# FFN gate and value with nodes on partitions, mixes in pairs, next weights split at the start of each unit

### What is the reference?

```python
def layernorm(x):                      # over the last axis
    ...
def last_ffn(x, W_r, W_k, W_v, mu_r, mu_k):          # x already normalised, [1, 1250, 1024]
    x_prev = concatenate([zeros, x[:, :-1, :]], axis=1)
    xr = mu_r * x + (1.0 - mu_r) * x_prev
    xk = mu_k * x + (1.0 - mu_k) * x_prev
    r = sigmoid(xr @ W_r)
    k_act = square(relu(xk @ W_k))
    return r * (k_act @ W_v)

x = x + first_gnn(layernorm(x), ...)
x = x + integer_ffn(layernorm(x), ...)
x = x + second_gnn(layernorm(x), ...)
x = x + last_ffn(layernorm(x), ...)
```

### What was edited?

Gate and value change places on TensorE: 125 nodes of `x` are held still (the output has nodes on partitions) and 512 columns of weights move. A stage has two column halves of four units; a unit brings 256 rows of the weights, and is 5 node tiles x 2 pieces of k x 3 products = 30 matmuls of 512 columns, where a block was 48 of 314 or 312. A column half holds five PSUM banks open over its four units. Product and sum then need no transpose: VectorE multiplies a bank by its gate and adds that to `X`, tile by tile, and the last stores are by node tile. Key blocks keep their form. Weights are split first in each unit on ScalarE, and in most units the mixes, now two at a time, wait on ScalarE until GpSimd has made the low part of the next weights. The loads of the gate's and the value's weights gather four pieces of 1 KB a partition; the splits write them in the order that the units read.

```diff
-MIX_AT = {5: (0, 1, 2, 3), 6: (4, 5, 6), 7: (7,)}
-STORES = [(0, 4), (4, 6), (6, 8)]
+UNITS = KD // 2
+KEY_MIX_AT = {2: 0, 4: 2, 5: 4, 6: 6}
+GATE_MIX_AT = {5: 0, 6: 2}
+LATE_MIX_AT = {0: 4, 1: 6}
+R_BANKS = [[(2, 3, 4, 5, 6), (7, 0, 1, 2, 3)], [(6, 7, 2, 3, 4), (5, 0, 1, 6, 7)]]
+V_BANKS = [[(4, 5, 0, 1, 2), (3, 4, 5, 0, 1)], [(4, 5, 6, 7, 0), (1, 2, 3, 4, 5)]]
+STORES = [(0, 2), (2, 4), (4, 5)]
...
-        def gate_bank(half, d, g, n):
-            return bank((4 if half == 0 and d < 2 else 0) + 2 * (d % 2) + g, n, 128)
-        def gate_at(d):
-            return (d + KD // 2) % KD
-        def weights(half, d):
-            return 2 if (half, d) == (0, 2) else d % 2
-        assert o_mixed + HP + 2 * HN <= o_w[0] and o_w[0] + D <= o_a
+        def weights(i):
+            return 2 if i == 2 else i % 2
+        def split_view(w):
+            return w.rearrange("p (j d m) -> p d j m", j=2, d=UNITS)
+        def raw_view(w):
+            return w.rearrange("p (d j m) -> p d j m", j=2, d=UNITS)
...
+            half, j = divmod(i, BLOCKS)
+            stage, u = divmod(j, KD)
+            if stage == 1:
+                return k_mm, 2 * (half * KD + u + 1)
+            c, last = divmod(u, UNITS)
+            if last == UNITS - 1:
+                return (r_mm, v_mm)[stage // 2], (2 * half + c + 1) * HT
+            return unit_mm, (4 * half + stage + c) * (UNITS - 1) + last + 1
...
+            def load_unit(i):
+                stage, u = divmod(i % BLOCKS, KD)
+                if stage == 1:
+                    sp.dma_start(w_raw[i % 2][:], W_ffn[i % BLOCKS]).then_inc(ld_block[i % 2], 16)
+                else:
+                    c, k = divmod(u, UNITS)
+                    d = stage * KD + c * UNITS
+                    sp.dma_start(w_raw[i % 2][:].rearrange("p (d e) -> p d e", d=UNITS),
+                                 W_ffn[d:d + UNITS, :, 256 * k:256 * (k + 1)].rearrange("d p e -> p d e")
+                                 ).then_inc(ld_block[i % 2], 16)
...
-            def store(half, d0, d1):
-                sp.wait_ge(y_out, 2 * (half * KD + d1))
-                nodes, columns = slice(half * HT, (half + 1) * HT), slice(d0 * 128, d1 * 128)
+            def store(half, t0, t1, columns):
+                nodes = slice(half * HT + t0, half * HT + t1)
                 move_rows(sp, out_t[:, nodes, columns], X[:, nodes, columns], stored)
-            load_weights(0, 2)
-            load_weights(1, 0)
-            store(0, 0, KD)
-            for d0, d1 in STORES:
-                store(1, d0, d1)
-            sp.wait_ge(stored, LANDED * (1 + len(STORES)))
+            for i in range(2, HALVES * BLOCKS):
+                sp.wait_ge(w_lo_set, i - 1)
+                load_unit(i)
+            sp.wait_ge(y_out, 2 * HT)
+            store(0, 0, HT, slice(0, D))
+            sp.wait_ge(y_out, 3 * HT)
+            store(1, 0, HT, slice(0, HALF))
+            for t0, t1 in STORES:
+                sp.wait_ge(y_out, 3 * HT + t1)
+                store(1, t0, t1, slice(HALF, D))
+            sp.wait_ge(stored, LANDED * (2 + len(STORES)))
...
                 pool.wait_ge(w_hi_set, i + 1)
-                pool.tensor_tensor(w_lo[b][:], w_raw[raw][:], w_hi[b][:].bitcast(F32),
+                pool.tensor_tensor(split_view(w_lo[b][:]), raw_view(w_raw[raw][:]), split_view(w_hi[b][:].bitcast(F32)),
                                    ALU.subtract).then_inc(w_lo_set, 1)
...
             pool.wait_ge(ln_out, 3 * NT + HT)
-            for i in (2, 3):
-                low_weights(i, i % 2, weights(0, i))
+            low_weights(2, 0, weights(2))
             for t in range(len(STATE_AT), NT):
                 add_state(t)
...
-            def add_back(n):
-                half, d = divmod(n, KD)
-                dve.wait_ge(turned_back, n + 1)
-                col = slice(d * 128, (d + 1) * 128)
-                for t0, cnt, b in ((0, 4, 4), (4, HT - 4, 5)):
-                    xt = X[:, half * HT + t0:half * HT + t0 + cnt, col]
-                    dve.tensor_tensor(xt, xt, bank(b, cnt * 128).rearrange("p (t f) -> p t f", t=cnt),
-                                      ALU.add).then_inc(y_out, 1)
+            def gated(half, c, t):
+                q = (2 * half + c) * HT + t
+                columns = slice(c * HALF, (c + 1) * HALF)
+                dve.wait_ge(gate_set, q + 1)
+                dve.wait_ge(v_mm, q + 1)
+                dve.tensor_tensor(gates[:, t, columns], bank(V_BANKS[half][c][t]), gates[:, t, columns],
+                                  ALU.mult).then_inc(value_set, 1)
+            def add_gated(half, c, t):
+                columns = slice(c * HALF, (c + 1) * HALF)
+                dve.wait_ge(value_set, (2 * half + c) * HT + t + 1)
+                xt = X[:, half * HT + t, columns]
+                dve.tensor_tensor(xt, xt, gates[:, t, columns], ALU.add).then_inc(y_out, 1)
+            def results(half, c):
+                for t in range(HT):
+                    gated(half, c, t)
+                    add_gated(half, c, t)
...
+            def mix_pair(m):
+                mix(m)
+                mix(m + 1)
+                low_mix(m)
+                low_mix(m + 1)
...
-                    for g, (c0, cn) in enumerate(REAL):
-                        dve.wait_ge(block_mm, 2 * (base + 2 * KD + d) + g + 1)
-                        if d == 0:
-                            dve.wait_ge(gate_set, 2 * KD * (half + 1))
-                        if n >= 2:
-                            dve.wait_ge(turned_back, n - 1)
-                        dve.tensor_tensor(prod[n % 2][:, c0:c0 + cn], bank(2 * (d % 2) + g, cn, 128),
-                                          gates[:, gate_at(d), c0:c0 + cn], ALU.mult).then_inc(prod_set, 1)
-                    if d:
-                        add_back(n - 1)
-            add_back(HALVES * KD - 1)
+            for k in range(0, KD, 2):
+                mix_pair(KD + k)
+            squares(0)
+            for u in range(2 * UNITS):
+                if u < HT:
+                    last_norm(HT + u)
+                if u in GATE_MIX_AT:
+                    if GATE_MIX_AT[u] == 0:
+                        dve.wait_ge(act_lo_set, 2 * KD)
+                    mix_pair(2 * KD + GATE_MIX_AT[u])
+                if u % UNITS == UNITS - 1:
+                    results(0, u // UNITS)
+            for k in LATE_MIX_AT.values():
+                mix_pair(2 * KD + k)
+            for k in range(0, KD, 2):
+                mix_pair(3 * KD + k)
+            squares(1)
+            for c in range(2):
+                results(1, c)
...
-                    act.wait_ge(block_mm, 2 * (i - 1))
+                    act.wait_ge(*used(i - 2))
                 act.wait_ge(ld_block[i % 2], 16 * (i // 2 + 1))
-                act.activation(w_hi[2 if i == 2 else i % 2][:], w_raw[i % 2][:], ACT.Copy).then_inc(w_hi_set, 1)
+                act.activation(split_view(w_hi[weights(i)][:]), raw_view(w_raw[i % 2][:]),
+                               ACT.Copy).then_inc(w_hi_set, 1)
...
+            def sigmoids(half, c):
+                for t in range(HT):
+                    q = (2 * half + c) * HT + t
+                    act.wait_ge(r_mm, q + 1)
+                    if half:
+                        act.wait_ge(y_out, c * HT + t + 1)
+                    act.activation(gates[:, t, c * HALF:(c + 1) * HALF], bank(R_BANKS[half][c][t]),
+                                   ACT.Sigmoid).then_inc(gate_set, 1)
...
+            for u in range(2 * UNITS):
+                if u + 1 > 2:
+                    high_weights(u + 1)
+                if u in KEY_MIX_AT:
+                    if KEY_MIX_AT[u] == 0:
+                        act.wait_ge(x3_ready, NT)
+                    else:
+                        act.wait_ge(w_lo_set, u + 2)
+                    mix_pair(KD + KEY_MIX_AT[u])
+                if u % UNITS == UNITS - 1:
+                    sigmoids(0, u // UNITS)
+            activations(0)
...
+            for u in range(2 * UNITS):
+                high_weights(BLOCKS + u + 1)
+                act.wait_ge(w_lo_set, BLOCKS + u + 2)
+                if u in LATE_MIX_AT:
+                    mix_pair(2 * KD + LATE_MIX_AT[u])
+                if u in KEY_MIX_AT:
+                    if KEY_MIX_AT[u] == 0:
+                        act.wait_ge(*used(BLOCKS - 1))
+                    mix_pair(3 * KD + KEY_MIX_AT[u])
+                if u % UNITS == UNITS - 1:
+                    sigmoids(1, u // UNITS)
+            activations(1)
+            for u in range(2 * UNITS - 1):
+                high_weights(BLOCKS + 2 * KD + u + 1)
...
-            def turn_back(n):
-                pe.wait_ge(prod_set, 2 * n + 2)
-                if n:
-                    pe.wait_ge(y_out, 2 * n)
-                for t in range(HT):
-                    last = pe.transpose(bank(4 + t // 4, 128, TN, (t % 4) * 128),
-                                        prod[n % 2][:, t * TN:(t + 1) * TN], ident[:, :])
```

(232 more changed lines are left out.)

### What did one profiled run look like?

One profiled execution on the slowest core, in us unless ns is written; L12 is line 12 of the kernel. 1 busy time (PEld: TensorE's weight loads), 2 busy tenths in 40 slices (PEclk: granted clock), 3 DMA queues, 4 the chain that ended last, 5 costly groups with the idle time before them and its releaser, 6 DMA issues.

```text
span 1151.5 us, 17002 instructions
## 1 busy us (share of the span) xinstructions
PE 1114.1 (97%) x5812; PEld 872.7 (76%) x5812; DVE 737.2 (64%) x1469; ACT 538.8 (47%) x1038; POOL 428.0 (37%) x394
## 2 busy tenths in 40 slices
PE   5999999999998999999999999999999999999997
PEld 3666555655576655578778777778999998999997
DVE  6888877867679877765884867757432347432222
ACT  8766666713058501344544645637533334533310
POOL 2133333392167011254444453662433323333331
PEclk9999999999999999999999999999999999999999
DMA  9100101062043200010000000000122221222234
GB/s 240 54 1 1 36 1 38 25 175 54 4 143 126 101 1 1 19 55 1 1 19 1 1 1 1 14 24 19 55 78 84 65 67 55 79 84 76 73 99 154
DMA packets 20576, 61.13 MB, mean 53 GB/s; under 512 B 2638, under 2 KB 6287, under 8 KB 20503
## 3 DMA queue, kind: packets, MB, share of 16 engines
q1 hardware_dynamic: 20503, 60.18, 17.6%
HBM read 55.06 MB, written 5.12 MB: 52 GB/s over the span
## 4 chain that ended last, share of the span: by engine, by line
PE 71%; issue 15%; DVE 8%; POOL 3%; ACT 3%; DMA 0%; DVEq 0%; SPq 0%; POOLq 0%; ACTq 0%
PE ps L1679 21%; PE ps L1730 14%; PE ps L1544 7%; PE ps L1598 6%; PE ps L1478 5%; PE ps L1462 4%; PE ps L1490 3%; PE ps L1497 3%; PE ps L1589 3%; POOL w_lo L563 3%; PE ps L1575 1%; DVE arena_high L621 1%; PE ps L1464 1%; PE ps L1451 1%; DVE st L603 1%
## 5 line engine op out<-in xcount | busy, mean ns | idle before, releaser
L1730 PE MATMUL ps<-x_hi,w_hi 128*128 128x314 f32 (+1 forms) x736 | 227.8, 310 | 2.7 <-POOL w_lo L563 2.5
L1730 PE MATMUL ps<-x_hi,w_lo 128*128 128x314 f32 (+1 forms) x736 | 226.0, 307 | 0.0
L1730 PE MATMUL ps<-x_lo,w_hi 128*128 128x314 f32 (+1 forms) x736 | 225.7, 307 | 0.0
L563 POOL TENSOR_TENSOR w_lo<-w_raw,w_hi 128x1024 fp32r<-128x1024 f32 x48 | 114.8, 2392 | 237.1 <-ACT w_hi L1295 235.0
L558 POOL TENSOR_TENSOR m_lo<-m_scratch,m_hi 125x500 fp32r<-125x500 f32 (+1 forms) x120 | 137.4, 1155 | 145.3 <-ACT m_hi L1304 145.1
L1679 PE MATMUL ps<-g_hi,m_hi 125*125 125x512 f32 x400 | 160.2, 401 | 2.2 <-DVE state L942 2.2
L1679 PE MATMUL ps<-g_lo,m_hi 125*125 125x512 f32 x400 | 158.3, 396 | 0.0
L1679 PE MATMUL ps<-g_hi,m_lo 125*125 125x512 f32 x400 | 157.9, 395 | 0.0
L1730 PEld LDWEIGHTS ps<-x_hi,w_hi 128*128 128x128 f32 x736 | 139.0, 189 | 3.3 <-issue 2.7
L1730 PEld LDWEIGHTS ps<-x_lo,w_hi 128*128 128x128 f32 x736 | 139.2, 189 | 0.0
L1730 PEld LDWEIGHTS ps<-x_hi,w_lo 128*128 128x128 f32 x736 | 139.0, 189 | 0.0
(11 more groups left out here) (185 smaller groups left out, 1935.1 us busy)
## 6 DMA issues: line engine op xcount, KB each, us to landing
w_raw<-in_W_ffn SPq DMA_DIRECT2D x48, 512.0 KB, 3.5
arena_high<-in_x SPq DMA_DIRECT2D x10, 448.0 KB
arena_high<-in_rhs SPq DMA_DIRECT2D x8, 512.0 KB, 3.6
arena_low<-in_rhs SPq DMA_DIRECT2D x8, 512.0 KB, 4.0
arena_low<-in_x SPq DMA_DIRECT2D x7, 448.0 KB
out_x<-arena_low SPq DMA_DIRECT2D x1, 2240.0 KB
arena_low<-in_W SPq DMA_DIRECT2D x1, 2048.0 KB, 9.0
arena_high<-in_wenc_t SPq DMA_DIRECT2D x4, 500.0 KB, 10.1
```

The source lines that it names most:

```text
L563: pool.tensor_tensor(w_lo[b][:], w_raw[raw][:], w_hi[b][:].bitcast(F32), ALU.subtract).then_inc(w_lo_set, 1)
L1730: last = pe.matmul(bank(2 * b + g, cn, 128), lhs[w_at][:, w], rhs_s[operand][:, k, c0:c0 + cn], start=(k == 0 and j == 0), stop=(k == KD - ...
```

### How fast was the old version?

| what | before |
|---|---|
| median of 3 runs (lowest to highest) | 1157.63 us (1155.49 to 1160.7) |
| the profiled execution's own time | 1153.28 us |
| its span in the profile | 1151.5 us |
| granted TensorE clock, share of full speed | 0.999 |
| TensorE matmul busy (share of the span) | 1114.1 us (97%) |
| VectorE, ScalarE, GpSimd busy | 737.2, 538.8, 428.0 us |
| stretch from 806 to 1152 us: L1730 matmuls of the last FFN's blocks | 3 x 736 |

### Did it help?

Faster: a run takes 1.3% less time than it did.

| what | before | after |
|---|---|---|
| median (lowest to highest), runs taken side by side | 1156.69 us (1155.49 to 1160.70) | 1139.99 us (1139.42 to 1144.23) |
| ratio after / before, 95% interval | | 0.987 (0.9851 to 0.9889) |
| span of the profiled execution | 1151.5 us | 1137.7 us |
| first matmul of the last FFN | 792.31 us | 793.54 us |
| end of its last matmul block or unit | 1143.83 us | 1132.79 us |

The account below looks back on a forecast made before the run. The prediction took TensorE to bound the last FFN: +2 us columns, -8 transposes, -5 waits, -1.5 tail, +1.5 allowed for stage changes, sum -11 us, giving 1147 us, between 1141 and 1154.

Parts of the forecast that it names:

- The direction: Whole kernel: faster by over 0.5% with chance 0.87, within 0.5% with 0.09, slower with 0.04.
- the main mechanism: Last FFN: TensorE hardly ever waits, some 6 us from 800 us on, so what leaves its queue shortens the time.
- 14 sets of five transposes: Last FFN, between blocks: each turn-back of five holds TensorE for 0.56 us; removing 14 gives -8 us.
- the tail: Behind the last block: 3.1 us becomes one multiply and one sum of 512 columns, about 1.5 us: -1.5 us.
- the waits for VectorE's sums: Transposes on TensorE waiting for sums, 3.4 us, about 1 of it in the tail, should go; part of -5 us.
- one wait for split weights: TensorE in the last FFN: the one wait of 2.5 us should go; part of -5 us.
- new ones: New TensorE waits: next weights ready in 3.5 us of a 7 us unit; 1.5 us allowed for stage changes.
- the term for the columns: Last FFN matmuls: same pace per column, 2% more columns in all, so 32 units cost about +2 us.
- way to a slower kernel: Units 4, 5, 6: ScalarE slips, split weights late; 0.7 us in each of 32 units costs 22 us, about 1168 us.

### Why was the prediction right about the cause and short on the size?

The prediction was 1147 us with a range of 1141 to 1154, 11 us less than before; the runs gave 15 us less by the ratio, and a median of 1139.99 us, 1 us below the range. Between the two profiled executions, both at a granted clock of 0.999, it is 13.8 us; the account below is of these. The direction and the main mechanism held, two sizes did not.

**The main cause: transposes left a full TensorE queue.** The prediction read that TensorE hardly waits in the last FFN, so that whatever leaves its queue shortens the time, and put 14 sets of five transposes at 0.56 us each, 8 us. In the kernel before, those sets stood between its blocks of 48 matmuls:

```profile
1128.84 0.55 PE ps L1752 x5
1129.39 6.94 PE ps L1730 x48
1136.33 0.55 PE ps L1752 x5
```

The 14 sets took 7.7 us of its queue. With 16 unread sets put back into the changed kernel, 15 of them ahead of the last matmul, it took 1146.61 us, 6.6 us more by the medians and 6.9 us more by the spans. So about half of the 13.8 us is the transposes' own time on TensorE, shown by that run. Of the rest, 4.0 us are waits that went, 1.8 us the tail, 1.0 us the last stores.

**The waits: right in total, but two parts of the change remove the same ones.** The prediction let the waits for VectorE's sums and one wait for split weights go (5 us) and allowed 1.5 us for new ones. In the trace of before TensorE waited 2.47 us for the low weights of block 4, and 0.85 and 1.52 us, ahead of two sets of transposes, for sums:

```profile
822.74 0.41 PE L1730 MATMUL ps<-x_hi,w_hi 128*128 128x314 f32 x1 [2.47 <-POOL w_lo L563]
...
962.70 0.78 PE L1752 MATMUL ps<-ident,arena_low 128*125 128x128 f32 x5 [0.85 <-DVE arena_low L1071]
...
972.30 0.78 PE L1752 MATMUL ps<-ident,arena_low 128*125 128x128 f32 x5 [1.52 <-DVE arena_low L1071]
```

These 4.84 us became 0.9 us. With the mixes in pairs alone, in the old layout, the kernel took 1151.58 us (ratio 0.995, 0.9934 to 0.9967), and these waits were 1.7 us; with the new layout and the mixes one by one again, it took 1138.96 us (ratio 0.9844, 0.9812 to 0.9875), and TensorE waited 0.9 us. So the layout, with the places that its program gives to mixes and splits, is enough for the whole gain. How much of it is that of the places alone was not tried.

**Why the pairs matter to VectorE and not to the time.** A mix that started 0.66 us after the start of GpSimd's difference ran until 0.67 us behind its end (2.40 us); one that started behind the difference took 0.86 us. Here are the two from the changed kernel with its mixes one by one again:

```profile
829.44 2.39 POOL L587 TENSOR_TENSOR w_lo<-w_raw,w_hi 128x1024 fp32r<-128x1024 f32 x1 [4.85 <-ACT w_hi L1326]
830.10 2.40 DVE L1073 SCALAR_TENSOR_TENSOR arena_low<-arena_high,mu 128x625 f32<-128x625 f32 x1 [0.85 <-ACT arena_high L1394]
...
834.02 0.86 DVE L1073 SCALAR_TENSOR_TENSOR arena_high<-arena_high,mu 128x625 f32<-128x625 f32 x1
```

The Trainium skill, "SBUF — State Buffer", section "SBUF: two separate sides", says of such a pair (VectorE with two SBUF inputs, GpSimd reading SBUF) that the port is locked for the whole instruction and the later one blocks until the first ends. The trace agrees: GpSimd kept its 2.39 us, and the mix ended shortly after it. TensorE's waits do not grow by it, since a unit lasts 7.0 us and the next weights were ready well inside it.

**The pace of TensorE: the cost put too high.** The prediction took 0.46 ns a column for both sizes of matmul, so that fewer and longer ones gain nothing, and charged 2 us for 2% more columns, from 7.0 us a unit. That step was off twice. At one pace for both sizes, 2.2% more columns would cost 32 units some 5 us (an estimate from 6.94 us a block), not 2. And the paces differ: a block's matmuls took 145 ns for 313 columns, 0.462 ns a column, and a unit's 232 to 233 ns for 512, 0.452 to 0.456, so the longer ones are 1 to 2% cheaper a column, which pays for most of the added columns. A unit took 6.95 to 7.00 us where a block with nothing between took 6.94. By the Trainium skill, "TensorE: Matmul & The Clock Gate", section "Back-to-back issue gap", the isolated gap is N/2.4 + 2.5 ns, an estimate of 216 ns for 512 columns and 133 ns for 313. The runs show 232 to 233 and 145 ns in this form (float32 operands), and the measurement decides; in both the longer matmuls are a little cheaper a column.

In the kernel before, moreover, a block ahead of a set of transposes took 7.02 to 7.04 us, and the two ahead of a set that waited 7.16 and 7.19 without the wait. Counted from start to start, its 48 blocks took 335.0 us, the 32 units and 16 key blocks of the changed kernel 334.3: not 2 us more but 0.7 less.

**What the sum had missed.** In the stretch from the first to the last matmul the traces give -7.7 us for the sets, -4.0 us for waits and -0.7 us for blocks and units, together the measured -12.3 but for rounding. Besides the term for the columns, the sum had missed the last stores: from the last sum to the end took 4.4 us before and 3.4 us after, when the last store held one tile of nodes (512 columns) instead of five tiles of 256 columns; that its size is the reason was not tested. The tail was put at -1.5 us, from 3.1 us before, and gave -1.8: with the second part of the last sum it had been 3.3 us. Against all this stands a start of the FFN 1.2 us later, which was there ahead of it.

**The way to a slower kernel did not come.** The prediction's way to a slower kernel was that ScalarE, held up by pairs of mixes in following units, would bring the split weights late. ScalarE began the splits in units 5, 6 and 7 of the first gate stage at 828.94, 835.65 and 842.61 us, where TensorE began the units at 828.46, 835.43 and 842.41 us. So it slipped by 0.5 us and caught up, and TensorE never waited for weights. The last of these splits, on ScalarE and then on GpSimd:

```profile
842.61 1.06 ACT L1326 ACTIVATE w_hi<-w_raw 128x1024 fp32r<-128x1024 f32 x1
843.75 2.41 POOL L587 TENSOR_TENSOR w_lo<-w_raw,w_hi 128x1024 fp32r<-128x1024 f32 x1 [4.58 <-ACT w_hi L1326]
```

The low part was done at 846.16 us, 3.2 us ahead of the block that needs it (849.4 us).

### What carries over to other kernels?

Where TensorE is full, choose which operand is held still by where the result must lie: an output that comes out as its consumer wants it saved here 7.7 us of transposes, the waits that hung on them and a part of the tail, at about the same pace a column. When a change has a layout and an order in it, run each alone before crediting either: here both removed much the same waits (4.84 us became 1.7 us with the order alone, 0.9 us with the layout), and the order was worth nothing that shows once the layout was there. Before calling two paces equal, carry a third digit: at 0.46 ns a column for both, the added columns would have cost some 5 us (an estimate), at 0.462 and 0.454 they cost about 1. In the sum, follow the last result to the end of its store; that stretch was 1.0 us shorter here, with a smaller last store.

### What was not expected of the hardware?

The pace of these matmuls went almost, but not quite, by columns: 145 ns at 313 columns (0.462 ns each) and 232 to 233 ns at 512 (0.452 to 0.456), with the operand that is held still loaded anew for each. And a mix on VectorE went from 0.86 to 2.40 us when it started 0.66 us into a GpSimd difference of 2.39 us, while GpSimd lost nothing (2403 ns mean with pairs behind it, 2403 ns with mixes beside it).
